# Two additions of 1024 columns per block move from GpSimd to VectorE in the attention stages of a graph network

**Trace summary.** The page is one execution under the profiler, slowest core; times in us unless marked ns, Lnnn a source line. Parts: engine busy times, 40 slices in busy tenths (PEclk is TensorE's granted clock), DMA queues, the critical chain, the costliest instruction groups (busy, mean ns, idle before and its releaser), DMA issues. The chain is left out here.

```text
span 4744.7 us, 54017 instructions
## 1 busy us (share of the span) xinstructions
PE 3663.4 (77%) x15798; PEld 2484.5 (52%) x15798; DVE 3648.6 (77%) x9444; ACT 1801.7 (38%) x3682; POOL 3458.8 (73%) x3540
## 2 busy tenths in 40 slices
PE   5888999996888888857777736766766666649997
PEld 4666777764555555535444424444444444436664
DVE  5999989996999999952111139999999999847775
ACT  1222333322444444432222225566566566412222
POOL 2444677747888888848888778888888888557776
PEclk9899999998999999979888867777777777779999
DMA  3555666653444444435555523333333333135553
GB/s 133 198 206 211 221 225 231 238 207 114 146 149 151 146 149 145 148 107 102 102 103 101 93 69 97 93 103 104 93 102 107 94 101 110 58 120 174 168 173 121
DMA packets 335987, 653.76 MB, mean 138 GB/s; under 512 B 61243, under 2 KB 241257, under 8 KB 323150
## 3 DMA queue, kind: packets, MB, share of 16 engines
q1 hardware_dynamic: 211086, 429.70, 26.6%
q0 software_dynamic: 122304, 220.50, 18.2%
q10 hardware_dynamic: 2304, 0.11, 0.0%
HBM read 351.95 MB, written 309.21 MB: 139 GB/s over the span
## 5 line engine op out<-in xcount | busy, mean ns | idle before, releaser
L870 PE MATMUL ps_sum<-msg,same 128*128 128x264 f32 x1960 | 646.0, 490 | 292.5 <-DVE msg L838 244.2
L870 PEld LDWEIGHTS ps_sum<-msg,same 128*128 128x128 f32 x1960 | 454.9, 242 | 473.3 <-DVE msg L838 274.4
L1223 DVE COPY adds_add<-ps_add_add 128x1024 f32<-128x1024 f32 x49 | 60.0, 1224 | 505.5 <-PE ps_add_add L1250 505.5
L429 PEld LDWEIGHTS ps_dots_d<-vec_cols,turns_d 128*128 128x128 f32 x3136 | 388.4, 197 | 113.8 <-issue 60.0
L452 PE MATMUL ps_rank_d<-pick,coefT_d 128*128 128x512 f32 x784 | 422.8, 625 | 1.8 <-DVE x_d L468 1.1
L566 POOL DMA_INDIRECT node_slot<-slot_s,one_idx x196 | 192.9, 984 | 298.3 <-DMA node_slot<-slot_s,one_idx 151.6
L1240 PE MATMUL ps_sum_add<-equal_add,mrow_add 128*128 128x256 f32 (+3 forms) x784 | 282.4, 524 | 160.9 <-ACT mrow_add L1174 160.9
L429 PE MATMUL ps_dots_d<-vec_cols,turns_d 128*128 128x64 f32 x3136 | 391.1, 280 | 7.2 <-ACT turns_d L420 6.6
L420 ACT ACTIVATE turns_d<-ps_turn_d 128x512 f32<-128x512 f32 x392 | 231.4, 594 | 426.5 <-PE ps_turn_d L410 420.3
L1405 ACT ACTIVATE y_g<-y_g,rs_g 128x256 f32<-128x256 f32 x392 | 202.6, 587 | 436.4 <-POOL rs_g L1322 436.4
L1139 POOL DMA_INDIRECT mid_rows<-adds_add,aidx_add x196 | 310.0, 1582 | 71.9 <-issue 58.9
(11 more groups left out here) (240 smaller groups left out, 9356.1 us busy)
## 6 DMA issues: line engine op xcount, KB each, us to landing
x_d<-x_dram SPq DMA_DIRECT2D x49, 2048.0 KB
out_dram<-x_d SPq DMA_DIRECT2D x49, 2048.0 KB, 7.3
ends<-dst_rows_dram SPq DMA_DIRECT2D x98, 256.0 KB, 3.6
run_rows<-kept_g SPq DMA_DIRECT2D x49, 512.0 KB, 3.3
mid_rows<-kept_g SPq DMA_DIRECT2D x49, 512.0 KB, 4.6
mid_rows<-own_g SPq DMA_DIRECT2D x49, 512.0 KB, 6.1
end_rows<-lifted_g SPq DMA_DIRECT2D x49, 512.0 KB, 3.1
end_rows<-y_g SPq DMA_DIRECT2D x49, 512.0 KB, 3.5
```

What stands on the lines that cost most here:

```text
L429: t = self.nc.tensor.matmul(self.ps_dots[k % 2][:, 3 * j:3 * j + DOTS], self.turns[q % 2][:, c, u * P:(u + 1) * P], self.m["vec_cols"][:, ...
L870: t = self.nc.tensor.matmul(self.ps_sum[j % 2][:, 0:H * HW], self.same[r % 2][:, tri(u, j):tri(u, j + 1)], self.msg[:, u, :, :].rearrange( ...
```

**Starting point.**

| | us |
|---|---|
| median of three runs | 4737.03 |
| the profiled execution, its own time | 4746.5 |
| the profiled execution, span | 4744.7 |
| busy over the span: PE, DVE, ACT, POOL | 3663.4, 3648.6, 1801.7, 3458.8 |
| attention 1 (1130 to 2150): DVE, POOL, PE busy | 882.25, 814.56, 816.26 of 1020 |
| attention 2 (2750 to 4130): DVE, POOL, PE busy | 1270.97, 1118.94, 922.50 of 1380 |

**Task.**

```python
edge_index = jnp.stack([src, dst])
x = _layernorm(x + _L0_gnn_ref(x, ...))                       # attention, 8 heads of 32, elu
x = _layernorm(x + _L1_gnn_ref(x, W, src, dst, edge_weight))  # weighted sum over edges
x = _layernorm(x + _L2_gnn_ref(x, edge_index, ...))           # attention, layer norm, elu, + x
x = _layernorm(x + _L3_gnn_ref(x, src, dst, edge_weight, W, b))

# inside an attention layer
alpha = leaky_relu(a_dst[dst] + a_src[src])
ex = jnp.exp(alpha - segment_max(alpha, dst)[dst])
alpha = ex / segment_sum(ex, dst)[dst]
out = segment_sum(feat[src] * alpha[:, :, None], dst)
```

**Patch.** The two additions leave GpSimd's list. In attention 1 VectorE does the one of block r+1 at the end of its step r, after the equality masks. In attention 2 it does the one of block k in the middle of its step, right ahead of the statistics of the row that it makes. Operands, tiles and semaphores stay as they are; the prologue of attention 1 is now three gathers in a row.

```diff
@@ attention 1, GpSimd
-                def add_own(r):
-                    pool.wait_ge(got_s[r % NS], 64 * (r // NS + 1))
-                    if r >= NO:
-                        pool.wait_ge(own_out[r % NO], 16 * (r // NO))
-                    nc.gpsimd.tensor_tensor(own[r % NO][:, :, :], raw_s[r % NS][:, :, :], row_of(m["elu_bias"][:, :], U), ALU.add
-                                            ).then_inc(own_added, 1)
...
-                gathers(0)
-                gathers(1)
-                add_own(0)
-                gathers(2)
-                add_own(1)
+                for r in range(3):
+                    gathers(r)
                 for r in range(G + 2):
                     if 0 <= r - 2:
                         norm(r - 2)
-                    if r + 2 < G:
-                        add_own(r + 2)
                     if r + 3 < G:
                         gathers(r + 3)
@@ attention 1, VectorE
+                def add_own(r):
+                    v.wait_ge(got_s[r % NS], 64 * (r // NS + 1))
+                    if r >= NO:
+                        v.wait_ge(own_out[r % NO], 16 * (r // NO))
+                    nc.vector.tensor_tensor(own[r % NO][:, :, :], raw_s[r % NS][:, :, :], row_of(m["elu_bias"][:, :], U), ALU.add
+                                            ).then_inc(own_added, 1)
...
                     if 1 <= r + 1 < G:
                         core.v_same(v, r + 1)
+                    if r + 1 < G:
+                        add_own(r + 1)
@@ attention 2, GpSimd
-                def shift(r):
-                    pool.wait_ge(lifted_ready, r + 1)
-                    if r >= NZ:
-                        pool.wait_ge(written[r % NZ], 64 * (r // NZ))
-                    nc.gpsimd.tensor_tensor(z[r % NZ][:, :, :], lifted[r % NL][:, :, :], row_of(m["b3_b"][:, :], U), ALU.add
-                                            ).then_inc(z_added, 1)
...
                     if 0 <= r - 2 < G:
                         scatter(r - 2)
-                    if 0 <= r + 1 < G:
-                        shift(r + 1)
@@ attention 2, VectorE
                 def z_stats(r, k):
+                    v.wait_ge(lifted_ready, k + 1)
+                    if k >= NZ:
+                        v.wait_ge(written[k % NZ], 64 * (k // NZ))
+                    nc.vector.tensor_tensor(z[k % NZ][:, :, :], lifted[k % NL][:, :, :], row_of(m["b3_b"][:, :], U), ALU.add
+                                            ).then_inc(z_added, 1)
                     v.wait_ge(z_added, k + 1)
```

**Predicted.** The prediction took VectorE to set the pace where the change acts. Savings of 48 us in attention 2 and 24 + 18 us in attention 1 summed to 90 us, giving 4647 us; it predicted 4650 us, between 4615 and 4705.

**Effect.** Faster: a run takes 2.4% less time than it did.

| | before | after |
|---|---|---|
| median, us | 4739.26 | 4624.69 (4617.82 to 4631.18) |
| ratio | | 0.9761, 95% interval 0.9743 to 0.9778 |
| span of the profiled execution, us | 4744.7 | 4616.0 |

The account below looks back on a forecast made before the run.

Parts of the forecast that it names:

- VectorE sets the pace where the change acts: Both attention stages: VectorE is the limit, busy 1270.97 of 1380 us in attention 2; main idle time in attention 1 35.5 us.
- VectorE stands still while GpSimd adds 1024 columns, and the stall leaves with the addition: Nearly every attention block: VectorE's one-partition product takes 2.95 us beside GpSimd's 2.36 us addition, otherwise 0.42 us.
- So 1.74 and 2.24 us per block come free: VectorE's path: stall time removed per block, 1.74 us in attention 1 and 2.24 us in attention 2.
- The new addition costs 1.23 us on VectorE: Both attention stages: each moved addition of 1024 columns takes VectorE 1.23 us, judged by a like one.
- GpSimd's list gets shorter, so it should not become the limit: Both attention stages: GpSimd's list loses 2.36 us per block, so GpSimd should not become the limit.
- 48 us in attention 2, from a stall that goes and an addition that comes: Attention 2: 48 x (2.24 - 1.23) = 48 us saved.
- 42 us in attention 1: 24 us of the same kind, and 18 us of idle time filled: Attention 1: 48 x (1.74 - 1.23) = 24 us, plus 18 us counted from 35.5 us of VectorE waiting for TensorE.
- The strongest other side: the stall stays, and VectorE gets longer by its additions, 4821 us: Rival: stall stays; VectorE gains 119 us of work less 35 us idle, about 4821 us; slower by over 0.5%: 0.04.

**Why the prediction was near, and which steps of it were wrong.**

The forecast was 4650 us, between 4615 and 4705; the kernel took 4624.69 us, 0.9761 of before. The main cause of the measured gain is not the one that the forecast named. **GpSimd's list of work set the pace of both attention stages before the change, and the change took one addition of 1024 columns (2.35 us) per block out of it.**

The forecast named a stall: VectorE stands still while GpSimd adds, which shows in a little product on one partition that took up to 2660 ns in place of 420. Two measurements decide between the two for attention 2. With the stall of VectorE alone taken away (a power of 12 columns, 2.45 us, in place of GpSimd's addition, VectorE's list untouched) a block took 27.50 us against 27.29: nothing gained. With GpSimd's list alone shortened (two of four scatters per block left out, the addition kept) it took 26.13 us. For attention 1 there are two of the first kind. With the stall taken away in the kernel before, a block took 20.26 us against 19.78. With the change made and GpSimd's list filled up again, it took 20.41 us (by the power) and 20.43 us (by an addition of 1024 columns on a scratch tile, which in nearly every block met no operation of VectorE that it could stop), against 18.86 us without a filler. No run shortened GpSimd's list alone in attention 1.

- *VectorE sets the pace where the change acts.* Wrong for the kernel before, though VectorE was busy for 964 of 1000 us in attention 2. Part of that busy time was waiting: an instruction that stands still counts as busy. Without the stall, the same VectorE waited 3.1 us per block for ScalarE's exponential, which hangs on GpSimd's chain of small operations. In the kernel before, that exponential ended at 3422.24 us and VectorE's operation that reads it began at 3422.27 us; such an arrival "just in time" is a second limit of the same height. After the change VectorE does set the pace of attention 2: doing its addition twice costs 1.25 us per block, all of it.
- *VectorE stands still while GpSimd adds 1024 columns, and the stall leaves with the addition.* Right. The product on one partition went from 2164 and 2660 ns to 421 and 424 ns, and a scratch addition put back on GpSimd brought the stall back in attention 2, on a copy that went from 378 to 2721 ns. The Trainium skill, "SBUF — State Buffer", section "Who interferes with whom", says that a VectorE instruction with two inputs in SBUF and a GpSimd instruction that reads SBUF contend, and that of two which contend the one issued first has the shared port pair for its whole length while the other is blocked. The trace agrees that one is blocked to the end of the other: the product ends 0.3 us after the 2.36 us addition. By the recorded starts it does not agree on the order, since the product that is held begins 0.3 us before the addition (3400.68 and 3400.98 us). The same section counts copies among the instructions that can take the shared ports; the copy of 2721 ns fits that.
- *So 1.74 and 2.24 us per block come free.* Right in the bookkeeping of VectorE's busy time and wrong as the reason for the gain: taken away alone, the stall gave nothing in either stage. A stall of this kind is worth only what it exceeds the wait that would take its place. With two scatters left out of GpSimd's list, the stall in the same kernel shrank from 2.2 to 1.1 us by itself. So it was the way in which VectorE was held to GpSimd's pace.
- *The new addition costs 1.23 us on VectorE.* Right: 1213 and 1208 ns. In attention 2 it could be afforded because the stall went: 25.95 us with the addition moved, against 26.13 us with two scatters left out and a stall of 1.1 us.
- *GpSimd's list gets shorter, so it should not become the limit.* Wrong in attention 1: it was the limit and stayed it. GpSimd waits for no other engine there, TensorE waits 68.5 us for its gathers, VectorE waits 55.5 us for TensorE's sums, and a second addition on VectorE costs only 0.38 us per block.
- *48 us in attention 2, from a stall that goes and an addition that comes.* Measured: 64 us. VectorE has little idle time in this stage in either kernel (54 us before, 53 us after), so its own account comes near the period whatever the cause: the product took 107 us less and the additions 58 us more, 49 us net, and 13 us came from its other operations. Why the block is shorter is GpSimd's list; how far it could get shorter was set by VectorE's, at 25.95 us.
- *42 us in attention 1: 24 us of the same kind, and 18 us of idle time filled.* Measured: 44 us, near by luck. The product took 89 us less and the additions 58 us more, 30 us net. The 18 us were mis-sized: VectorE's idle time from the first block's probabilities to the last's was 87 us before and 83 us after, so at most 4 us were filled. The 35.5 us of waiting for the probabilities went, and a wait of 55.5 us for TensorE's sums came up behind it. Another 10 us came from other operations of VectorE.
- *The strongest other side: the stall stays, and VectorE gets longer by its additions, 4821 us.* It did not come. The kernel with the change and a scratch addition on GpSimd took 4821.88 us, but the agreement of the totals is luck in part: its stall stays in attention 2 only, and attention 1 is longer by GpSimd's list.

Open: with the stall gone and the power on GpSimd, blocks took 0.2 to 0.6 us more than before, though the power is only 0.09 us longer than the addition in attention 2 and 0.08 us shorter in attention 1. GpSimd's other operations get longer or shorter when they meet other operations of VectorE: in attention 2 one product of 24 columns in its chain went from 234 to 1185 ns, and four of its issues from 1197 to 998 ns each. No run separates these.

**What to carry to other kernels.**

An engine that is busy for nearly all of a stage need not be what limits it: look whether one of its small instructions has a mean far above its twins (2660 ns against 420 ns), and whether the data that it needs next arrive just in time. If both are so, price the stall and the other engine's list separately: here taking the stall away alone gave nothing, and shortening the other list alone gave 1.16 us per block. Before counting a stall as time saved, ask what the stalled engine would wait for instead. A filler of the same length that does not touch memory in bulk, put in place of the suspect, tells in one run whether the stall or the list is the cause.

**What the runs showed of the hardware.**

- VectorE and GpSimd can run in lock step with hardly a wait on record on either side. In attention 2 the kernel before took 27.4 to 27.5 us in most blocks, and GpSimd's chain began 4.1 to 4.3 us after VectorE's probabilities; after the change it was 26.0 to 26.2 us and 0.5 us. The one is stretched where it meets the other.
- In attention 1 the mean hides two lengths. After the change 22 of the 48 periods are 17.6 to 17.7 us and most of the others 19.3 to 20.6 us, by how GpSimd's list meets VectorE's; before, nearly all were 19.1 to 21.7 us.
- The stretching goes both ways. In the kernel before with a power for the addition, GpSimd's product of 24 columns takes 1.23 us instead of 0.23, and ends 0.09 us after the operation of VectorE beside which it began:

```profile
3425.20 1.21 DVE L1472 SCALAR_TENSOR_TENSOR lifted_g<-row_s_g,elu_lnb 128x1024 f32<-128x1024 f32 x1
3425.27 1.23 POOL L91 TENSOR_TENSOR wk_g<-wk_g 128x24 f32<-128x24 f32 x1
```

- GpSimd's issue of an indirect DMA is stretched too, though not each time. In the kernel after it takes 1.0 us alone and up to 2.0 us beside VectorE's operations of 1024 columns with two inputs:

```profile
3302.36 1.03 POOL L1324 DMA_INDIRECT out_dram<-z_g,only_src  x1 [0.30 <-issue]
...
3303.61 1.21 DVE L1476 SCALAR_TENSOR_TENSOR y_g<-y_g,row_d_g 128x1024 f32<-128x1024 f32 x1
3303.69 2.01 POOL L1324 DMA_INDIRECT out_dram<-z_g,only_src  x1 [0.31 <-issue]
```

- The mean of that group of issues went from 1007 ns before to 1229 ns after the change, so GpSimd gave back part of the 2.36 us. In attention 1 its list lost 2.35 us, and the period, which is its list's length, only 0.92 us.
- GpSimd's addition of 1024 columns does not stop all of VectorE: a product or a copy was held until its end (2.95 and 2.72 us), statistics that began beside it took 1.39 us as without it.
- A power is dear on GpSimd: 12 columns took 2.27 us in attention 1 and 2.45 us in attention 2, and 24 columns 4.21 us, beside 2.36 us for the addition of 1024 columns. It did not shut VectorE's product out, which stayed at 0.42 to 0.43 us.
